# Context loads two blocks ahead, and the first context block split by VectorE piece by piece

**Trace summary.** How to read it: one execution, slowest core, us unless ns; L and a number is a source line. 1 busy time by engine, 2 the same in 40 slices (tenths; PEclk the granted TensorE clock), 3 DMA queues, 4 the chain that set the end, 5 groups by cost and what they waited for, 6 DMA issues and landing times. The chain is left out here.

```text
span 2383.5 us, 38349 instructions
## 1 busy us (share of the span) xinstructions
PE 2250.3 (94%) x15560; PEld 1591.0 (67%) x15560; DVE 1813.3 (76%) x2353; ACT 918.1 (39%) x1305; POOL 429.4 (18%) x410
## 2 busy tenths in 40 slices
PE   4999999999998999999999999999989999979887
PEld 3887777877785555555555555555567889868676
DVE  4788888888888978787878787878756667661676
ACT  3222332323323545455554545554423323423321
POOL 1455463553642200000000000000030000024100
PEclk9999999999998999999999999999999999989898
DMA  6355555555555434434433334333220000060100
GB/s 159 128 184 201 170 196 177 184 201 172 193 179 183 147 116 125 125 121 124 121 121 123 125 117 125 117 124 123 81 70 19 1 1 1 1 223 29 49 1 18
DMA packets 152848, 278.57 MB, mean 117 GB/s; under 512 B 16224, under 2 KB 28512, under 8 KB 152672
## 3 DMA queue, kind: packets, MB, share of 16 engines
q1 hardware_dynamic: 152672, 276.11, 36.4%
HBM read 165.69 MB, written 110.36 MB: 116 GB/s over the span
## 5 line engine op out<-in xcount | busy, mean ns | idle before, releaser
L520 DVE TENSOR_TENSOR sums<-sums,probs 128x1024 f32<-128x1024 f32 x496 | 607.4, 1225 | 175.0 <-ACT probs L553 174.7
L323 DVE TENSOR_REDUCE maxima<-sc 128x2 f32<-128x1024 f32 x512 | 599.2, 1226 | 94.3 <-PE sc L362 94.0
L553 ACT ACTIVATE probs<-sc 128x1024 f32<-128x1024 f32 x512 | 488.4, 1028 | 453.0 <-PE sc L579 453.0
L376 PE MATMUL work_k<-ctxT,wkv 64*128 64x512 f32 x2304 | 618.8, 393 | 32.0 <-POOL ctxT L299 32.0
L378 PE MATMUL work_v<-wkv,ctxT 64*128 64x512 f32 x2304 | 619.0, 393 | 0.0
L376 PEld LDWEIGHTS work_k<-ctxT,wkv 64*128 64x128 f32 x2304 | 427.7, 186 | 120.6 <-POOL ctxT L299 38.4
L591 PE MATMUL po<-probs,v 128*64 128x512 f32 x2048 | 467.5, 598 | 0.0
L378 PEld LDWEIGHTS work_v<-wkv,ctxT 64*128 64x128 f32 x2304 | 427.6, 186 | 4.8
L576 PE MATMUL sc<-q,k_hi 64*128 64x512 f32 x2048 | 420.0, 407 | 0.7 <-ACT max_rows L546 0.7
L591 PEld LDWEIGHTS po<-probs,v 128*64 128x64 f32 x2048 | 135.7, 136 | 267.1 <-issue 196.5
L576 PEld LDWEIGHTS sc<-q,k_hi 64*128 64x128 f32 x2048 | 192.5, 186 | 145.1 <-issue 102.2
(11 more groups left out here) (234 smaller groups left out, 2355.8 us busy)
## 6 DMA issues: line engine op xcount, KB each, us to landing
keys_hi<-k_hi SPq DMA_DIRECT2D x128, 256.0 KB, 2.0
keys_lo<-k_lo SPq DMA_DIRECT2D x128, 256.0 KB, 2.4
values<-v_out SPq DMA_DIRECT2D x32, 1024.0 KB, 4.8
k_hi<-keys_hi SPq DMA_DIRECT2D x128, 256.0 KB, 2.7
k_lo<-keys_lo SPq DMA_DIRECT2D x128, 256.0 KB, 3.0
v<-values SPq DMA_DIRECT2D x128, 256.0 KB, 2.7
ctx_raw<-in_ctx SPq DMA_DIRECT2D x32, 768.0 KB, 9.6
w_raw<-in_L_attn_w SPq DMA_DIRECT2D x8, 1024.0 KB, 13.7
```

The lines of the kernel that those rows point to most:

```text
L323: dve.tensor_reduce(t.maxima[:, j, qt, :, g], sc[:, m % 2], AX.X, ALU.max).then_inc(sc_free, 1)
L376: k = pe.matmul(work_k[:, pair % 2, :], t.wkv[upper, a, c, g * P:(g + 1) * P], ctxT[upper, j % 2, b, c, :], start=first, stop=last)
L520: dve.tensor_tensor(s, s, probs[:, i % PS], ALU.add).then_inc(sum_dve, 1)
L553: act.activation(probs[:, i % PS], sc[:, i % SS], ACT.Exp, scale=SCALE).then_inc(p_done, 1)
```

**Timings so far.**

| what | us |
|---|---|
| median of 3 runs | 2378.53 (2378.07 to 2380.27) |
| the profiled execution's own time | 2385.21 |
| span of that execution | 2383.5 |
| TensorE busy (matmul) over the span | 2250.3 (94%) |
| VectorE busy over the span | 1813.3 (76%) |
| VectorE maxima L323, busy, x512 | 599.2 (first starts at 69.2, last at 744.3) |
| weights' low part on VectorE, L184, 3 of 128x1024 | 3.50 |
| stretch 60 to 751: TensorE, VectorE, GpSimd busy | 661.11, 601.31, 328.99 |
| granted TensorE clock, 60 to 106 | 0.93 |
| granted TensorE clock in the 14 stretches of 43 us from 106 to 708 | 1.00 in eleven, 0.96 in three |

**Reference program.**

```python
x = x + _L0_xattn_ref(_layernorm(x), ctx_768, Wq, Wk, Wv, Wo, bo)   # ctx_768: 8192 x 384
...
q = (x @ Wq).reshape(b, n, h, d).transpose(0, 2, 1, 3)              # 16 heads of 64
k = (context @ Wk).reshape(b, -1, h, d).transpose(0, 2, 1, 3)
v = (context @ Wv).reshape(b, -1, h, d).transpose(0, 2, 1, 3)
sim = jnp.einsum('bhid,bhjd->bhij', q, k) * scale
attn = jax.nn.softmax(sim, axis=-1)
out = jnp.einsum('bhij,bhjd->bhid', attn, v)
```

**Modification.** The SyncE queue loads context block j + 2 at pair g = 0 of block j, once the low part of block j is made. GpSimd splits block j + 1 in pairs g = 0 to 5 in place of 1 to 6. The low part of block 0 is made by VectorE, each piece as ScalarE's high piece is there. TensorE waits in pair 0 for each high piece and each low piece by itself, and in every pair the two products with the context's high part come first and the one with its low part last.

```diff
@@ -260,6 +260,8 @@
         ctx_hi, ctx_lo = sem("ctx_hi"), sem("ctx_lo")
         k_full, v_full, k_hi_done, k_free, v_free = (sem(n) for n in ("k_full", "v_full", "k_hi1_done", "k_free", "v_free"))
         sc_full, sc_free, k_lo_done = sem("sc1_full"), sem("sc1_free"), sem("k_lo1_done")
+        first_lo = sem("first_ctx_lo")
+        context_split = lambda j, part: (first_lo, part + 1) if j == 0 else (ctx_lo, (j - 1) * PARTS + part + 1)
         block = ctx.enter_context(nc.Block())
 
         @block.sync
@@ -270,9 +272,9 @@
                     sp.wait_ge(k_lo_done, pair + 1)
                     sp.dma_start(t.keys_hi[g, j], f32(k_hi[:, pair % KEY_SLOTS, :])).then_inc(t.k_stored[pair % KEY_SLOTS], 16)
                     sp.dma_start(t.keys_lo[g, j], f32(k_lo[:, pair % KEY_SLOTS, :])).then_inc(t.k_stored[pair % KEY_SLOTS], 16)
-                    if g == 1 and 1 <= j < NSB - 1:
-                        sp.wait_ge(ctx_lo, (j + 1) * PARTS)
-                        t.load_context(sp, j + 1)
+                    if g == 0 and j + 2 < NSB:
+                        sp.wait_ge(*context_split(j, PARTS - 1))
+                        t.load_context(sp, j + 2)
                     if g % KT == KT - 1:
                         half = g // KT
                         sp.wait_ge(v_free, pair + 1)
@@ -299,8 +301,6 @@
                 pool.tensor_tensor(ctxT[:, j % 2, 1, c], t.ctx_raw[:, j % 2, c], f32(ctxT[:, j % 2, 0, c]), ALU.subtract)\
                     .then_inc(ctx_lo, 1)
 
-            for part in range(PARTS):
-                context_lo(0, part)
             for j in range(NSB):
                 for g in range(G):
                     pair = j * G + g
@@ -309,12 +309,16 @@
                         pool.wait_ge(t.k_stored[pair % KEY_SLOTS], 32 * (pair // KEY_SLOTS))
                     pool.tensor_tensor(k_lo[:, pair % KEY_SLOTS, :], k_out[:, pair % 2, :], f32(k_hi[:, pair % KEY_SLOTS, :]),
                                        ALU.subtract).then_inc(k_lo_done, 1)
-                    if j + 1 < NSB and 1 <= g <= PARTS:
-                        context_hi(j + 1, g - 1)
-                        context_lo(j + 1, g - 1)
+                    if j + 1 < NSB and g < PARTS:
+                        context_hi(j + 1, g)
+                        context_lo(j + 1, g)
 
         @block.vector
         def _(dve):
+            for part in range(PARTS):
+                c = slice(part * PART, (part + 1) * PART)
+                dve.wait_ge(ctx_hi, part + 1)
+                dve.tensor_tensor(ctxT[:, 0, 1, c], t.ctx_raw[:, 0, c], f32(ctxT[:, 0, 0, c]), ALU.subtract).then_inc(first_lo, 1)
             for j in range(NSB):
                 for g in range(G):
                     for qt in range(TT):
@@ -365,18 +369,22 @@
             for pair in range(PAIRS):
                 j, g = divmod(pair, G)
                 half, kt = divmod(g, KT)
-                if g == 0:
-                    pe.wait_ge(ctx_lo, (j + 1) * PARTS)
+                if g == 0 and j:
+                    pe.wait_ge(*context_split(j, PARTS - 1))
                 if pair >= 2:
                     pe.wait_ge(k_free, pair - 1)
                     pe.wait_ge(v_free, pair - 1)
-                for i, (a, b) in enumerate(TERMS):
+                for i, (b, a) in enumerate(TERMS):
                     for c in range(C6):
                         first, last = i == 0 and c == 0, i == 2 and c == C6 - 1
+                        if pair == 0 and i == 0:
+                            pe.wait_ge(ctx_hi, c // PART + 1)
+                        if pair == 0 and b == 1:
+                            pe.wait_ge(*context_split(0, c // PART))
                         k = pe.matmul(work_k[:, pair % 2, :], t.wkv[upper, a, c, g * P:(g + 1) * P], ctxT[upper, j % 2, b, c, :],
                                       start=first, stop=last)
-                        v = pe.matmul(work_v[:, pair % 2, :], ctxT[lower, j % 2, a, c, kt * P:(kt + 1) * P],
-                                      t.wkv[lower, b, c, half * 512:(half + 1) * 512], start=first, stop=last)
+                        v = pe.matmul(work_v[:, pair % 2, :], ctxT[lower, j % 2, b, c, kt * P:(kt + 1) * P],
+                                      t.wkv[lower, a, c, half * 512:(half + 1) * 512], start=first, stop=last)
                         if last:
                             k.then_inc(k_full, 1)
                             v.then_inc(v_full, 1)
```

**Estimate beforehand.** TensorE was taken to set the pace in this stage, its stalls paid in full. Savings of 20.7 + 7.1 = 27.8, plus about 1, gave 2378.5 - 29 = 2349.5, predicted as 2350 us, between 2343 and 2358.

**After the run.** Change in run time: -1.6%.

| | before | after |
|---|---|---|
| median, us | 2379.40 (2378.07 to 2382.08, 4 runs) | 2341.57 (2341.06 to 2342.98, 4 runs) |
| profiled execution, us | 2385.21 | 2341.38 |
| its span, us | 2383.5 | 2339.6 |
| mean granted clock over the span | 0.977 | 0.982 |

The ratio is 0.984, with a 95% interval of 0.9824 to 0.9857. The kernel is 37.8 us faster.

A forecast was written before the change was run, and what follows sets the result against it.

The forecast's parts named there:

- the boundary waits: At the context block boundaries: TensorE's 14 waits for the last low piece vanish; minus 20.7 us, perhaps 23 with weight loads.
- a way to a slower result: In the stage: a TensorE without pauses could be throttled, 28 us lost, ending at 2385 us; slower given 0.01.
- The start: At the stage's start: TensorE begins behind ScalarE's first piece, at about 52.9 in place of 60.45; minus 7 us.
- GpSimd's room: In each 5.07 us pair: GpSimd needs about 3.2 us, ending in the sixth pair; VectorE needs 4.68 us and can follow.
- The range: For the whole kernel's time: between 2343 and 2358 us, around a forecast of 2350 us.

**Why the prediction was right on the mechanism and short on the size.**

**The main cause, the boundary waits.** The stage makes the keys and values in 16 context blocks of 8 pairs of heads. It was forecast that the earlier load would remove TensorE's 14 waits for the last low piece of the next context block, which GpSimd made too late because it had waited for the load. It did, and this is the main cause of the outcome: with that load alone moved two blocks ahead the kernel took 2349.88 us against 2376.87, 27.0 us less, where the whole change brought 37.8 (2379.40 to 2341.57). After it every pair of the stage starts 5.04 us after the one before, and in the traces the span from the first to the last key fell from 671.90 to 639.85 us.

**What failed: the size of that term.** The prediction took 20.7 us, the sum of TensorE's idle times in the list of waits, and gave 1 us more for all else (it named 23 us as possible). The trace of before loses 32.05 us at these boundaries and the load alone gave 27.0 us by the medians. In the trace three costs hang on the pauses beyond their idle time. First their edges: in the flow products start every 0.23 us though each row is 0.39 us long, so an idle time counted from a row's end is too short, and the second product after the pause starts 0.11 us late, some 3.8 us over 14 pauses. Second the clock: in three places 3.4 us ran at half clock (1.2 in place of 2.4 GHz), by estimate 5.1 us lost. Third the pace: in six of the 14 blocks behind a pause the pairs followed at 5.09 and not at 5.04 us, some 1.7 us; why stays open.

**The clock was read as something apart.** The prediction saw that the clock had dipped in three stretches of 43 us in the kernel before (0.96 of full speed) and used them only for a way to a slower result, by which a TensorE without pauses would be slowed more, 28 us in the stage. The runs show the opposite. The falls stood behind pauses of 1.84, 1.77 and 2.40 us; without pauses there was none in the 600 us and more of the stage in three kernels (the whole change, the load alone two blocks ahead, the load alone one pair earlier). With the load and GpSimd's pieces one pair later, and so with pauses of 6.07 us on average, there was one at each of 15 boundaries, and the kernel took 2476.01 us. This agrees with the Trainium skill, "TensorE: Matmul & The Clock Gate", section "HAM oscillation — how this bites in real kernels", which describes an engine that waits for data in each round and starts each round at the low clock.

**The start.** It was forecast that TensorE would start behind ScalarE's first high piece of the first block, follow ScalarE for six steps and find VectorE's low pieces ready: minus 7 us. The trace shows 7.13 us less from ScalarE's first piece to the first key. TensorE's steps follow ScalarE's at 0.52 us, and the low pieces take 0.68 us to start with and end at 56.15 us, before they are wanted at 58.23. With the part on the first block and the reordered products alone the kernel took 2367.84 us, 9.0 us less than before, with an interval of 5.7 to 11.2 that holds the 7.1. Which of its three pieces (VectorE, waits by piece, the low product last) brings how much was not tried.

**GpSimd's room.** It was forecast that GpSimd, at about 3.2 us of work in 5.07 us, would end in its sixth pair and that VectorE could follow a faster TensorE. Both hold: the trace after shows idle time on GpSimd in every pair, pairs 5.04 us apart and no low piece waited for.

**Two blocks ahead was not needed.** With the load issued one pair earlier (5.04 us) in place of two blocks ahead the kernel took 2350.12 us, the same as the 2349.88 us, though GpSimd still waited 93.7 us for its loads. Moving GpSimd's pieces one pair forward added nothing to the stage either: the load alone reaches the 639.85 us of the whole change.

**The range.** It was 1.4 us short. The baseline scatters by more than that: the profiled execution of before took 2385.21 us, and the medians of before were 2379.40 and 2376.87 us on the two occasions. Against the second the whole change brought 35.3 us, still more than the 29 us of the forecast. The two parts alone sum to 36.0 us, so within this scatter they make up the whole.

**What to carry to other kernels.**

A short wait of the engine that sets the pace costs more than its row in the list of waits: price it by the distance between the starts before and after it against the distance in the flow, and look at the granted clock in the microseconds behind it. Here 20.7 us of idle time were worth 27 us by the medians and 32 us in the trace. A wait on a helper engine costs only by what comes too late at the engine that wants it, so the cure is measured by that lateness (2.4 us at most here; a shift of 5.04 us was enough, less was not tried) and not by the length of the transfer (11.7 us waited for each). Where such waits recur, ask by how little the load has to move before restructuring more.

**What the runs showed of the hardware.**

- Pauses of TensorE of 1.77, 1.84, 2.11 and 2.40 us were followed by 3.4 us at half clock, beginning 1.2 to 1.5 us after work went on, while others of 1.74, 2.00 and 2.30 us were not. So a fall is not a matter of the pause's length alone in this range; what else decides was not found.
- At all 15 pauses of 4.18 to 7.08 us the clock fell too, and there before work went on (by 0.3 to 4.5 us). TensorE then worked at half clock for another 2.9 to 6.2 us.
- The cost of a pause grew faster than its length: 0.81 us beyond the idle time at 1.5 us, where three of 14 had a fall of the clock, and 2.45 us at 6.1 us, where all had one.
- In a stage whose TensorE never pauses, the 119 intervals between the starts of its pairs from block 1 on were equal to about 0.01 us in three kernels (5.04 us), though DMA moved some 180 to 198 GB/s beside it. From GpSimd's first key operation to its last it was 639.85 us in each of them. In the kernels with pauses some blocks ran at 5.09 us a pair (six in the kernel before), always from one pause to the next; the cause was not found.
